# A four-layer graph network kernel: rings of gathered rows in the attention stage, and eleven blocks of slot look-ups moved to the stage before

## The chip, the cores and the metric

One core of a Trainium2 chip runs the whole program. The metric is device time in microseconds for one execution; the time before is the median of three runs. TensorE is called PE, VectorE DVE, ScalarE ACT, GpSimd POOL and SyncE SP. POOL issues the indirect transfers (gathers and scatters by index), SP nearly all others. Each engine runs its own list of instructions strictly in order and waits on semaphores.

## The reference, cut to what matters

The input has 100,000 nodes with 128 values each and 25,000 edges sorted by target. Four graph layers run one after another, each on a normalised, rectified copy of x whose result is added to x. The change touches the second layer, an attention over edges and self loops:

```python
proj = (x @ W_lin.T).reshape(N, H, C)          # H = 4, C = 32
ps, pd = proj[src], proj[dst]
z = leaky_relu(ps + pd, 0.2)
logits = einsum('ehc,hc->eh', z, att) + reduced[:, None] * W_eb[:, 0][None, :]
mx = segment_max(logits, dst)
e = exp(logits - mx[dst])
denom = segment_sum(e, dst)
attn = e / maximum(denom[dst], 1e-12)
out = segment_sum(attn[:, :, None] * ps, dst).reshape(N, H * C) + x @ W_res.T + bias
```

A node that no edge names only meets dense work (a normalisation and a matmul in each layer).

## The kernel before, in words

The program has stages A, N, W, B, C, D, E and F. The edges are handled in 25 blocks of 1000, a block being 125 partitions x 8 tiles. A node that occurs as target or source has a slot; `slot_of` in device memory maps node to slot, and stages after A keep rows by slot. Stages B, C and D also push other nodes' blocks through the four dense layers as filler; that is the `Tick`: four units, called layer 3, 2, 1 and 0 here in the order in which they stand in the code (k = 0 to 3). Unit k = 4 in stage C (`uD`) computes the three products of the next layer for the targets.

Stage B projects the rows and, on POOL, writes `slot_of`: `name_sources`, then `name_leads` (200 scatters, L1307). Then POOL has nothing to do until stage C.

Stage C is the attention (L1405 to L1676). For each block i:

- POOL: `find_slots` gathers the 8 tiles' source slots from `slot_of` into `slot_s` (L1468); `target_rows` gathers the target rows into `pv` (L1461); `source_rows` gathers the source rows into `pu` (L1475). Each is 8 gathers. `pv` and `pu` have one buffer each: the next `pv` waits until ACT has copied the last one to `pv_kept` (`keep_pv`, L1614), and the next `pu` waits until DVE has read the last one in `values` (`s_V`, L1585).
- DVE: `self_logits` (from pv), `logits` (pu + pv, L1528), `maxima` (two scans, L1553), `exponents` (L1564), `values` (L1576), `finish` (L1587), and the filler's `stats`, `coef`, `end` for units 0 to 4.
- PE: `turn_logits` (two halves), `turn_maxima` (L1660), `carry` (L799), three `sums` (L823) that share one PSUM bank, and for each unit `turn` (L515) and `multiply` (L544). Three PSUM banks go round for the products of `multiply`; a product waits until the one three before it has been taken.
- ACT: `norm` (L495), `take_turned` (L531), `std` (L475), `logit_rows`, `keep_pv`, `exponentials`, `keep_carry` (L806), `keep_sums` (L841) and `second` (L1630), which evicts the six products of unit 4.
- SP: loads and stores, among them `move_carry` (L811), a small DMA that puts the carried sums into the last row of V; `sums` of the same block wait for it.

So the data of a block go pu, pv, logits, maxima, exponents, values, carry, move_carry, sums, keep_sums, finish.

The order on each engine is written by hand: `pipeline(..., places=...)` gives each step a number. Its whole part says how many blocks the step lags, its fraction where it stands in the period's list (L400). A place is a rank and no time. The order of `maxima` to `values` on DVE before is: maxima, stats of unit 4, exponents, end of unit 0, coef of unit 4, end of unit 1, values. On POOL it is source_rows(n-2), target_rows(n-1), find_slots(n).

At the start of each stage `prime` (L179) issues one small DMA on POOL for each DMA semaphore, one after the other: three in stage C, two in stage B.

Of the kernel before, what the change touches and what calls it, by code (L numbers as in the profile page):

```python
# [26 lines left out]
ALU = mybir.AluOpType  # L27
# [3 lines left out]
P = 125  # L31
J = 8
B = P * J
C = 128
# [80 lines left out]
def gnn_program(nc, x, src_pt, dst_pt, run_last, run_last_before, run_end_before, dst_next_pt, src_row, dst_row, dst_prev_row,  # L115
# [630 lines left out]

    NAMED = 4
    NAME_AFTER = (3, 7)

# [511 lines left out]
    with ExitStack() as ctx:  # L1261
# [15 lines left out]
        s_2st = [sem(f"stored_part2{n}") for n in range(3)]  # L1277
        s_map, s_lmap = dma_sem(ctx, "B_source_named"), dma_sem(ctx, "B_lead_named")
        tick = Tick(x0, final, s_x0, s_fin, 3)
        uD = Unit("D1", a0b["D"], [("lin1", None, "A"), ("res1", bias3["l1"], "D")],  # L1280
# [124 lines left out]
    with ExitStack() as ctx:  # L1405
# [26 lines left out]
        s_con, s_con2, s_set = sem("att_loaded"), sem("eb_loaded"), sem("constants_set")  # L1432
        s_pu, s_pv, s_slots = (dma_sem(ctx, "C_" + n) for n in ("src_rows", "dst_rows", "slots_fetched"))
        s_dr, s_rl = sem("equalities_loaded"), sem("res_loaded")
        s_lg, s_ls, s_kept = sem("logits_ready"), sem("self_logits_ready"), sem("pv_kept")
        s_lT, s_lgT, s_G, s_R = sem("logits_turned"), sem("logits_row_ready"), sem("maximum_ready"), sem("maximum_turned")
# [15 lines left out]

        def kept_rows(i):

            return pv_kept[:, bass.ds((i % 2) * J, J), :]

        @block.gpsimd
        def _(pool):
            prime(pool)

            def target_rows(pool, i):  # L1461

                if i > 0:
                    wait_sw(pool, s_kept, START + i)
                for j in range(J):
                    gather(pv[:, j, :], proj1[:, :], column(slot_d, i, j)).then_inc(s_pv, 16)

            def find_slots(pool, i):  # L1468

                if i > 0:  # L1470
                    wait_sw(pool, s_slots, FIRST + i * (16 * J))
                for j in range(J):
                    gather(column(slot_s, i, j), slot_of[:, :], column(src_i, i, j)).then_inc(s_slots, 16)

            def source_rows(pool, i):  # L1475

                if i == EIT - 1:
                    wait_sw(pool, s_slots, FIRST + EIT * (16 * J))
                if i > 0:
                    wait_sw(pool, s_V, START + i)  # L1480
                for j in range(J):
                    gather(pu[:, j, :], proj1[:, :], column(slot_s, i, j)).then_inc(s_pu, 16)
            pipeline(pool, 1, [target_rows, find_slots, source_rows],
                     places=(1.5, 0.83, 2.17))

        @block.sync
        def _(sp):
# [15 lines left out]
            def store_parts(sp, i):  # L1503
                for q, to in enumerate((own(self2["D"], i), rows(fwd2, i), rows(bwd2, i))):
# [3 lines left out]
                                                    store_parts, runs.move_carry],  # L1508
                     places=(1.19, 2.06, 0.69, 0.31, 0.81, 1.56, 2.44, 0.94))
            for s_ in (s_fin, s_xst, *s_2st):  # L1510
# [3 lines left out]
        def _(v):  # L1514
# [13 lines left out]
            def logits(v, i):  # L1528

                step = ch["logits"].start(v, i)  # L1530
                v.wait_ge(s_ls, START + i + 1)
                v.wait_ge(s_pu, FIRST + i * (16 * J) + 16 * J)
                step(DV.tensor_tensor(z[:, :, :], pu[:, :, :], kept_rows(i), ALU.add))
                step(DV.scalar_tensor_tensor(out=z[:, :, :], in0=z[:, :, :], scalar=SLOPE, in1=z[:, :, :],
# [6 lines left out]
            def self_logits(v, i):  # L1541
                step = ch["self"].start(v, i)
                v.wait_ge(s_kept, START + i + 1)
                v.wait_ge(s_arg, START + i)

                step(DV.scalar_tensor_tensor(out=zs[:, :, :], in0=kept_rows(i), scalar=SLOPE, in1=kept_rows(i),
                                             op0=ALU.mult, op1=ALU.max))
# [28 lines left out]
            def values(v, i):  # L1576
                v.wait_ge(s_ex, START + i + 1)
                DV.tensor_tensor(heads(V[:, :, 0:C]), heads(pu[:, :, :]), spread(part(ex, 0)), ALU.mult)
                DV.tensor_copy(V[:, :, C:CH], part(ex, 0))
# [7 lines left out]
            def finish(v, i):  # L1587
# [10 lines left out]
                DV.tensor_tensor(heads(mixed[:, :, :]), heads(runs.total[:, :, 0:C]), spread(gd[:, :, :]), ALU.mult)  # L1598
                step(DV.tensor_tensor(heads(zf[:, :, :]), heads(kept_rows(i)), spread(ed[:, :, :]), ALU.mult))
                v.wait_ge(s_rl, START + i * 32 + 32)  # L1600
# [7 lines left out]
                        values, finish],  # L1608
                     places=(1.25, 1.14, 1.81, 1.36, 1.19, 1.92, 1.53, 1.42, 2.03, 2.31, 1.86, 1.69, 0.08,
                             0.47, 0.64, 0.75, 0.97, 1.58))  # L1610

        @block.scalar
        def _(a):
            def keep_pv(a, i):  # L1614
                a.wait_ge(s_pv, FIRST + i * (16 * J) + 16 * J)
                a.wait_ge(s_x2, i + (START - 1))
                AC.activation(kept_rows(i), pv[:, :, :], ACT.Copy).then_inc(s_kept, 1)

            def logit_rows(n):
# [20 lines left out]
            pipeline(a, st.period, st.scalar()  # L1640
                     + [second, logit_rows(0), logit_rows(1), keep_pv, exponentials,
                        runs.keep_carry, keep_first,
                        runs.keep_sums(1), runs.keep_sums(2)],
                     places=(2.46, 2.11, 1.93, 2.59, 2.2, 2.07, 2.76, 2.54, 2.28, 2.89, 2.63, 2.98, 2.8, 2.67,
                             3.33, 1.37, 1.41, 0.5, 1.72, 1.85, 2.02, 2.15, 2.24))

        @block.tensor
        def _(pe):
# [18 lines left out]
            def carry(pe, i):  # L1667
# [4 lines left out]
                        runs.sums(1), runs.sums(2)],  # L1672
                     places=(1.62, 1.32, 1.85, 1.68, 1.91, 1.74, 2.21, 2.03, 2.44, 2.09, 0.5, 0.56, 0.79, 0.97,
                             1.15, 1.26, 1.38))
# [477 lines left out]
```

## Time and profile before

| What | us |
|---|---|
| median of three runs | 5819.66 |
| lowest, highest | 5803.45, 5851.82 |
| profiled execution, its own time | 5825.88 |
| span of the profiled execution | 5824.2 |
| its granted TensorE clock | 0.829 of full |
| busy: PE, DVE, ACT, POOL | 4144.5, 3981.1, 3754.8, 3324.5 |

Busy time counts an engine's instructions without the waits between them. No engine is busy throughout: PE, the busiest, is at 71% of the span, DVE at 68%. The shares are means over stages that differ, so stage C has to be read by itself: from about 2228 us (its first DMA on POOL) to about 3459 us (the first of stage D).

### The profile page before, as it was taken

Reading aid. Unit: us, or ns where it says so; the run is one execution under the profiler, and the core shown is the slowest. Engines: PE = TensorE matmul, PEld = TensorE weight load, DVE = VectorE, ACT = ScalarE, POOL = GpSimd, SP = SyncE. Lnnn points to the kernel's source line nnn. Section 1 sums busy time; section 2 is a strip of 40 time slices with the busy share of each in tenths; the row PEclk is TensorE's granted clock in tenths of the full one; section 3 lists DMA queues with packets and bytes.
Section 4 is the critical chain, followed back from the end, with each engine's and each line's share of the span. In section 5 each row is a group of like instructions: output and inputs, shape, how many; then the busy total and the mean of one; then the engine's idle time right before and its main releaser. Section 6 shows DMA issues by size and latency. Waiting matters only on the chain. (4 is left out here: it accounts for less than half of the span.)

```text
span 5824.2 us, 89306 instructions
## 1 busy us (share of the span) xinstructions
PE 4144.5 (71%) x25979; PEld 3386.6 (58%) x25979; DVE 3981.1 (68%) x12438; ACT 3754.8 (64%) x9030; POOL 3324.5 (57%) x2432
## 2 busy tenths in 40 slices
PE   2777777678888883777777768888888677743332
PEld 2666656567767672666666657776667566632221
DVE  5888888677777773888888867777777677731111
ACT  2777777679888883667667668888888655520000
POOL 4666666122247715777777715656565445558887
PEclk9888888789998996787888879999999877765555
DMA  5777777246568763444444435555555599943332
GB/s 129 211 200 211 206 206 199 78 125 170 160 166 158 162 162 80 102 122 111 108 113 113 121 97 119 128 127 122 118 124 139 119 250 243 244 118 81 80 81 73
DMA packets 710696, 826.75 MB, mean 142 GB/s; under 512 B 215187, under 2 KB 551261, under 8 KB 710212
## 3 DMA queue, kind: packets, MB, share of 16 engines
q1 hardware_dynamic: 478706, 707.58, 44.8%
q0 software_dynamic: 231008, 113.34, 11.3%
q8 instruction: 214, 3.51, 0.3%
q14 instruction: 270, 2.21, 0.1%
q10 hardware_dynamic: 498, 0.11, 0.0%
HBM read 450.88 MB, written 371.83 MB: 141 GB/s over the span
## 5 line engine op out<-in xcount | busy, mean ns | idle before, releaser
L1741 POOL DMA_INDIRECT back_sums<-D_bs,D_idx x200 | 414.7, 2074 | 208.7 <-issue 99.7
L711 POOL DMA_INDIRECT slot_of<-slot_v,once_i x200 | 257.4, 1287 | 424.1 <-DMA slot_of<-slot_v,once_i 363.1
L509 ACT ACTIVATE D_h<-xl,D_off,D_sm 125x128 f32<-125x128 f32 x1200 | 476.8, 482 | 13.5 <-DVE D_off L491 11.8
L711 POOL DMA_INDIRECT out<-E_x4S,E_outs x200 | 287.8, 1439 | 252.7 <-DVE E_x4S L2002 154.7
L706 POOL DMA_INDIRECT D_fu<-fwd,slot_s x200 | 260.3, 1301 | 279.7 <-PE D_T L837 208.4
L803 PE MATMUL F_carry<-F_pu,run_ends 125*9 125x129 f32 x400 | 88.8, 415 | 390.6 <-DMA F_pu<-proj,slot_s 390.6
L2076 DVE TENSOR_SCALAR F_rc<-F_run_total 125x8 f32<-125x8 f32 x25 | 5.8, 233 | 512.9 <-ACT F_run_total L846 512.9
L706 POOL DMA_INDIRECT slot_s<-slot_of,src_i x200 | 320.6, 1603 | 61.9 <-issue 60.7
L509 ACT ACTIVATE A_h<-A_xg,shift,scale 125x128 f32<-125x128 f32 x800 | 318.1, 482 | 58.0 <-PE A_gram L521 34.1
L706 POOL DMA_INDIRECT C_pu<-proj,slot_s x200 | 250.7, 1254 | 178.7 <-DVE C_run_kept L1585 124.7
L706 POOL DMA_INDIRECT A_xv<-x,dst_i x200 | 243.8, 1219 | 167.2 <-issue 163.0
L706 POOL DMA_INDIRECT A_xu<-x,src_i x200 | 250.0, 1250 | 151.0 <-DVE A_a0S L1045 94.3
L527 PE MATMUL D_tp<-ident,D_h 125*128 125x125 f32 x1600 | 248.3, 286 | 118.6 <-ACT D_h L509 118.6
L711 POOL DMA_INDIRECT slot_of<-slot_e,lead_i x200 | 265.2, 1326 | 99.1 <-issue 95.4
L809 ACT ACTIVATE F_run_kept<-F_carry 9x129 f32<-9x129 f32 x25 | 6.7, 269 | 481.8 <-PE F_carry L804 481.8
L527 PE MATMUL C_tp<-ident,C_h 125*128 125x125 f32 x1000 | 167.3, 315 | 190.6 <-ACT C_hT L541 127.0
L706 POOL DMA_INDIRECT C_pv<-proj,slot_d x200 | 265.7, 1328 | 61.0 <-issue 61.0
L803 PEld LDWEIGHTS F_carry<-F_pu,run_ends 125*9 125x9 f32 x400 | 51.3, 133 | 424.2 <-DMA F_pu<-proj,slot_s 358.5
L706 POOL DMA_INDIRECT F_pu<-proj,slot_s x200 | 254.4, 1272 | 61.9 <-issue 57.3
L527 PE MATMUL B_tp<-ident,B_h 125*128 125x125 f32 x1400 | 193.2, 278 | 120.1 <-ACT B_hT L541 95.3
L711 POOL DMA_INDIRECT out<-F_outb,lead_i x200 | 239.6, 1198 | 68.3 <-issue 64.2
L527 PEld LDWEIGHTS D_tp<-ident,D_h 125*128 125x128 f32 x1600 | 186.7, 147 | 155.9 <-ACT D_h L509 132.7
(436 smaller groups left out, 14439.5 us busy)
## 6 DMA issues: line engine op xcount, KB each, us to landing
A_xg<-x SPq DMA_DIRECT2D x100, 448.0 KB
back_sums<-A_zero SPq DMA_DIRECT2D x50, 451.5 KB
D_x<-x SPq DMA_DIRECT2D x50, 448.0 KB
out<-D_final SPq DMA_DIRECT2D x50, 448.0 KB
A_drow<-dst_row SPq DMA_DIRECT2D x25, 492.2 KB
A_srow<-src_row SPq DMA_DIRECT2D x25, 488.3 KB
D_srow<-src_row SPq DMA_DIRECT2D x25, 488.3 KB
E_backD<-back_sums SPq DMA_DIRECT2D x25, 451.5 KB
```

Of the source, the lines that this page charges most:

```text
L509: ins = AC.activation(h[:, j, 0:C], self.u[k].x[:, j, :], ACT.Relu, scale=scale[:, j:j + 1], bias=shift[:, j:j + 1])
L527: ins = PE_.transpose(self.tp[half][:, j * P:(j + 1) * P], h[:, half * HALF + j, 0:C], ident[0:P, 0:P])
L706: return GP.indirect_dma_start(out=to, out_offset=None, in_=table, in_offset=bass.IndirectOffsetOnAxis(ap=index, axis=0))
L711: return GP.indirect_dma_start(out=table, out_offset=bass.IndirectOffsetOnAxis(ap=index, axis=0), in_=of, in_offset=None, bounds_check=lim ...
L803: PE_.matmul(out_, ends[:, j * R:(j + 1) * R], self.values(i)[0:P, j, :], start=j == 0, stop=False)
L809: AC.activation(self.kept[:, :], self.carry_bank[0:R, :], ACT.Copy).then_inc(self.s_kept, 1)
L1741: GP.indirect_dma_start(out=back[:, :], in_=bs[:, n, :], in_offset=None, compute_op=ALU.add, out_offset=bass.IndirectOffsetOnAxis(ap=colum ...
L2076: step(DV.tensor_scalar(rc8[:, :], runs.total[:, :, C], 1.0, None, ALU.max))
```

## The change

`pu` becomes a ring of two buffers and `pv` a ring of three, each buffer with a semaphore of its own. `pv_kept` and ACT's `keep_pv` go; DVE reads `pv` itself. `source_rows(i)` now waits for `values(i-2)`, `target_rows(i)` for `finish(i-3)`. The look-ups of blocks 0 to 10 (88 gathers) move from stage C to the end of stage B's list on POOL, behind `name_leads` and with a wait for their landing. Stage C primes six semaphores, stage B three. All places of stage C are new.

```diff
+    FOUND = 11
@@ stage B, POOL, after name_leads
             pool.wait_ge(s_lmap, FIRST + 16 * T)
+            for i in range(FOUND):
+                for j in range(J):
+                    gather(column(slot_s, i, j), slot_of[:, :], column(src_i, i, j)).then_inc(s_found, 16)
+            pool.wait_ge(s_found, FIRST + FOUND * (16 * J))
@@ stage C
-        pu, pv = tile("pu", [P, J, C]), tile("pv", [P, J, C])
-        pv_kept = tile("pv_kept", [P, 2 * J, C])
+        pu, pv = ([tile(f"{n}{k}", [P, J, C]) for k in range(r)] for n, r in (("pu", 2), ("pv", 3)))
...
             def target_rows(pool, i):
-                if i > 0:
-                    wait_sw(pool, s_kept, START + i)
+                if i >= 3:
+                    wait_sw(pool, s_x2, START + i - 2)
...
             def find_slots(pool, i):
-                if i > 0:
-                    wait_sw(pool, s_slots, FIRST + i * (16 * J))
+                if i < FOUND:
+                    return
+                if i > FOUND:
+                    wait_sw(pool, s_slots, FIRST + (i - FOUND) * (16 * J))
...
             def source_rows(pool, i):
-                if i > 0:
-                    wait_sw(pool, s_V, START + i)
+                if i >= 2:
+                    wait_sw(pool, s_V, START + i - 1)
...
-                step(DV.tensor_tensor(z[:, :, :], pu[:, :, :], kept_rows(i), ALU.add))
+                step(DV.tensor_tensor(z[:, :, :], pu[i % 2][:, :, :], pv[i % 3][:, :, :], ALU.add))
...
-            def keep_pv(a, i):
-                a.wait_ge(s_pv, FIRST + i * (16 * J) + 16 * J)
-                a.wait_ge(s_x2, i + (START - 1))
-                AC.activation(kept_rows(i), pv[:, :, :], ACT.Copy).then_inc(s_kept, 1)
```

The orders that the new places give, one period n of each list (the number behind a step is the block's lag; the filler's and unit 4's steps carry the unit's number, and uN stands for it):

```
DVE  coef u4 (2), end u1 (2), end u2 (2), exponents (1), stats u0 (1), self_logits (0), values (1), coef u0 (1),
     end u3 (2), stats u1 (1), stats u2 (1), coef u1 (1), coef u2 (1), logits (0), finish (1), end u0 (1), stats u4 (1), maxima (0)
PE   multiply u3 (2), carry (1), sums 0 (1), turn u0 (1), sums 1 (1), multiply u4 (2), sums 2 (1), turn u1 (1), turn_logits 0 (0),
     multiply u0 (1), turn_logits 1 (0), turn u2 (1), multiply u1 (1), multiply u2 (1), turn_maxima (0), turn u3 (1), turn u4 (1)
ACT  std u4 (2), turned u2 (2), norm u4 (2), turned u3 (2), exponentials (1), std u0 (1), turned u4 (2), keep_carry (1), norm u0 (1),
     keep_sums 0 (1), std u1 (1), std u2 (1), keep_sums 1 (1), second (2), keep_sums 2 (1), turned u0 (1), norm u1 (1), norm u2 (1),
     logit_rows 0 (0), turned u1 (1), logit_rows 1 (0), norm u3 (1)
POOL target_rows (1), find_slots (0), source_rows (1)
```

In the order before, `multiply u4` stands behind `sums 2` on PE, `second` behind `keep_sums 2` on ACT, and turn u3, turn u4 stand between `carry` and `sums 0`.

## Rows read from the trace of the kernel before

**Rows 1.** Windows, stage C: us, busy of PE, PEld, DVE, ACT, POOL; granted clock; DMA.
```profile
2237.00:3430.00 1193.00, 852.44 (x5120) 702.16 (x5121) 942.49 (x2460) 763.57 (x1719) 837.04 (x600) 0.78 0.41 106
```
**Rows 2.** Tile view of the source rows: DVE's reader, ns min/median/max, first and last start.
```profile
L1533 DVE TENSOR_TENSOR C_z<-C_pu,C_pv_kept x25: 1218/1224/1290, 2288.9 to 3379.1; 125x1024 f32<-125x1024 f32 x25
```
**Rows 3.** Waits in 2350 to 3350 us: who waited, for whom, us in total, times, longest.
```profile
ACT C_pv_kept L1617 <- DMA C_pv<-proj,slot_d: 89.8, 22, 6.7
DVE C_mf L1570 <- PE C_R L1665: 88.9, 22, 6.7
...
DVE xl L670 <- PE C_mm L559: 27.1, 26, 1.9
...
DVE xl L666 <- PE C_mm L559: 17.0, 22, 0.8
...
DVE C_z L1533 <- DMA C_pu<-proj,slot_s: 10.6, 11, 1.3
```
**Rows 4.** Groups by line on POOL, 2350 to 3350 us: busy, mean ns, idle before.
```profile
L706 POOL DMA_INDIRECT slot_s<-slot_of,src_i x171 | 279.7, 1636 | 52.1 <-issue 52.1
L706 POOL DMA_INDIRECT C_pv<-proj,slot_d x176 | 235.1, 1336 | 53.7 <-issue 53.7
L706 POOL DMA_INDIRECT C_pu<-proj,slot_s x176 | 221.1, 1256 | 152.9 <-DVE C_run_kept L1585 106.0 <-issue 46.9
```
**Rows 5.** Timeline of POOL in one block: start us, us, instruction, idle before.
```profile
2724.22 1.20 POOL L706 DMA_INDIRECT C_pu<-proj,slot_s  x1 [4.03 <-DVE C_run_kept L1585]
...
2747.86 2.10 POOL L706 DMA_INDIRECT C_pv<-proj,slot_d  x1 [0.31 <-issue]
```
**Rows 6.** Timeline of ACT around the same block.
```profile
2746.80 0.60 ACT L1636 ACTIVATE C_part<-C_mm 125x512 f32<-125x512 f32 x1 [0.28 <-PE C_mm L559]
...
2754.14 1.06 ACT L1617 ACTIVATE C_pv_kept<-C_pv 125x1024 f32<-125x1024 f32 x1 [3.13 <-DMA C_pv<-proj,slot_d]
2755.11 3.17 ACT L509 ACTIVATE C_h<-xl,C_off,C_sm 125x128 f32<-125x128 f32 x8
2758.18 1.03 ACT L541 ACTIVATE C_hT<-C_tp 128x500 f32<-128x500 f32 x2
```
**Rows 7.** Timeline of PE around the same block, and one later turn.
```profile
2758.89 1.37 PE L527 MATMUL C_tp<-ident,C_h 125*128 125x125 f32 x8 [3.09 <-ACT C_hT L541]
2760.18 1.84 PE L1664 MATMUL C_R<-ident,C_G 4*125 4x4 f32 x8
...
2769.06 1.97 PE L803 MATMUL C_R<-C_V,run_ends 125*9 125x132 f32 x16
...
2771.27 1.08 PE L527 MATMUL C_tp<-ident,C_h 125*128 125x125 f32 x8
...
2774.45 0.94 PE L837 MATMUL C_T<-C_V,C_run_S 126*125 126x132 f32 x6 [0.67 <-DMA C_V<-C_run_kept]
...
2803.76 1.90 PE L527 MATMUL C_tp<-ident,C_h 125*128 125x125 f32 x8 [5.95 <-ACT C_hT L541]
```
**Rows 8.** Timeline of PE: the carry of the block before.
```profile
2726.27 3.21 PE L803 MATMUL C_R<-C_V,run_ends 125*9 125x132 f32 x16
```
**Rows 9.** Timeline of DVE: finish begins, maxima begin, statistics begin.
```profile
2700.94 0.18 DVE L1592 TENSOR_TENSOR C_den<-C_run_total,C_ex 125x32 f32<-125x32 f32 x1
...
2707.11 2.28 DVE L1558 TENSOR_TENSOR_SCAN C_F<-C_apart,C_f_last,C_lgT 4x1000 f32<-4x1000 f32 x1
...
2712.07 1.62 DVE L463 BATCH_NORM_STATS2 C_st<-C_x2b 125x6 f32<-125x128 f32 x8
```
**Rows 10.** Windows: a stretch at low clock (columns as in the stage's window).
```profile
2713.00:2731.00 18.00, 17.48 (x78) 13.91 (x78) 11.40 (x30) 10.49 (x26) 11.61 (x9) 0.56 0.20 41
```
**Rows 11.** Timeline of POOL: end of stage B's list, stage C's first DMA and gather.
```profile
2065.09 1.20 POOL L711 DMA_INDIRECT slot_of<-slot_e,lead_i  x1 [0.30 <-issue]
2228.08 0.57 POOL L182 DMA_DIRECT2D scratch<-slot_v  x1 [161.79 <-POOLq L192]
...
2237.77 1.27 POOL L706 DMA_INDIRECT slot_s<-slot_of,src_i  x1 [1.29 <-DMA scratch<-slot_v]
```

More of the change, by code:

```diff
@@ L1278, in gnn_program @@
         s_map, s_lmap = dma_sem(ctx, "B_source_named"), dma_sem(ctx, "B_lead_named")
+        s_found = dma_sem(ctx, "B_slots_found")
         tick = Tick(x0, final, s_x0, s_fin, 3)
@@ L1432, in gnn_program @@
         s_con, s_con2, s_set = sem("att_loaded"), sem("eb_loaded"), sem("constants_set")
-        s_pu, s_pv, s_slots = (dma_sem(ctx, "C_" + n) for n in ("src_rows", "dst_rows", "slots_fetched"))
+        s_slots = dma_sem(ctx, "C_slots_fetched")
+        s_pu, s_pv = ([dma_sem(ctx, f"C_{n}{k}") for k in range(r)] for n, r in (("src_rows", 2), ("dst_rows", 3)))
         s_dr, s_rl = sem("equalities_loaded"), sem("res_loaded")
-        s_lg, s_ls, s_kept = sem("logits_ready"), sem("self_logits_ready"), sem("pv_kept")
+        s_lg, s_ls = sem("logits_ready"), sem("self_logits_ready")
         s_lT, s_lgT, s_G, s_R = sem("logits_turned"), sem("logits_row_ready"), sem("maximum_ready"), sem("maximum_turned")
@@ L1477, in source_rows @@
                 if i == EIT - 1:
-                    wait_sw(pool, s_slots, FIRST + EIT * (16 * J))
-                if i > 0:
-                    wait_sw(pool, s_V, START + i)
+                    wait_sw(pool, s_slots, FIRST + (EIT - FOUND) * (16 * J))
+                if i >= 2:
+                    wait_sw(pool, s_V, START + i - 1)
                 for j in range(J):
-                    gather(pu[:, j, :], proj1[:, :], column(slot_s, i, j)).then_inc(s_pu, 16)
+                    gather(pu[i % 2][:, j, :], proj1[:, :], column(slot_s, i, j)).then_inc(s_pu[i % 2], 16)
             pipeline(pool, 1, [target_rows, find_slots, source_rows],
-                     places=(1.5, 0.83, 2.17))
+                     places=(1.17, 0.5, 1.83))
         @block.sync
@@ L1508, in _ @@
                                                     store_parts, runs.move_carry],
-                     places=(1.19, 2.06, 0.69, 0.31, 0.81, 1.56, 2.44, 0.94))
+                     places=(2.06, 2.94, 1.31, 0.44, 1.19, 2.69, 3.56, 1.81))
             for s_ in (s_fin, s_xst, *s_2st):
@@ L1542, in self_logits @@
                 step = ch["self"].start(v, i)
-                v.wait_ge(s_kept, START + i + 1)
+                v.wait_ge(s_pv[i % 3], FIRST + (i // 3 + 1) * (16 * J))
                 v.wait_ge(s_arg, START + i)
-                step(DV.scalar_tensor_tensor(out=zs[:, :, :], in0=kept_rows(i), scalar=SLOPE, in1=kept_rows(i),
+                step(DV.scalar_tensor_tensor(out=zs[:, :, :], in0=pv[i % 3][:, :, :], scalar=SLOPE, in1=pv[i % 3][:, :, :],
                                              op0=ALU.mult, op1=ALU.max))
@@ L1577, in values @@
                 v.wait_ge(s_ex, START + i + 1)
-                DV.tensor_tensor(heads(V[:, :, 0:C]), heads(pu[:, :, :]), spread(part(ex, 0)), ALU.mult)
+                DV.tensor_tensor(heads(V[:, :, 0:C]), heads(pu[i % 2][:, :, :]), spread(part(ex, 0)), ALU.mult)
                 DV.tensor_copy(V[:, :, C:CH], part(ex, 0))
@@ L1640, in _ @@
             pipeline(a, st.period, st.scalar()
-                     + [second, logit_rows(0), logit_rows(1), keep_pv, exponentials,
+                     + [second, logit_rows(0), logit_rows(1), exponentials,
                         runs.keep_carry, keep_first,
                         runs.keep_sums(1), runs.keep_sums(2)],
-                     places=(2.46, 2.11, 1.93, 2.59, 2.2, 2.07, 2.76, 2.54, 2.28, 2.89, 2.63, 2.98, 2.8, 2.67,
-                             3.33, 1.37, 1.41, 0.5, 1.72, 1.85, 2.02, 2.15, 2.24))
+                     places=(1.7, 1.39, 1.25, 1.89, 1.75, 1.48, 2.07, 1.8, 1.52, 2.16, 1.98, 2.3, 2.11, 2.02,
+                             2.61, 0.84, 0.93, 1.2, 1.34, 1.43, 1.57, 1.66))
         @block.tensor
```

14 lines of the change are left out of this document (6 added, 8 removed).

## The prediction

> **What bounds the kernel now.** I read the window of stage C first [rows 1]: no engine is busy throughout, DVE is the busiest with 942 of 1193 us, and PE has a granted clock of 0.78. So the stage waits more than it works, and the question is for what. The first instruction of `logits` runs 25 times between 2288.9 and 3379.1 us [rows 2]: (3379.1 - 2288.9) / 24 = 45.4 us a block.
>
> The list of waits over 22 blocks shows where DVE stands idle [rows 3]: 88.9 us for the turned maxima, 27.1 and 17.0 us for products of the filler, 10.6 us for source rows. That is 143.6 / 22 = 6.5 us a block, so DVE's own work with its gaps is 45.4 - 6.5 = 38.9 us. DVE hardly waits for source rows; it waits for PE. ACT in its turn waits 89.8 us for target rows, 4.1 a block.
>
> POOL comes next [rows 4]. Per block its gathers cost 8 x (1.636 + 0.305) = 15.5 us for slots, 8 x (1.336 + 0.305) = 13.1 for pv, 8 x (1.256 + 0.27) = 12.2 for pu: 40.8 in all, and 4.8 of waiting for `values`. So POOL has slack as well, and the 24 gathers by themselves are not the bound.
>
> The timelines close the loop. `values` frees pu and POOL starts at 2724.22; 16 gathers later the last pv is issued, at 2747.86 + 2.10 = 2749.96 [rows 5]. It lands and `keep_pv` starts at 2754.14, with one norm and one eviction behind it on ACT, until 2759.2 [rows 6]. Only then PE can turn that unit, and the maxima stand behind it on PE's list [rows 7], then exponents and `values` on DVE, and POOL again. One buffer for pu, one for pv, and three lists in order make 45 us. The look-ups are not on this loop: they run while POOL would wait anyway.
>
> **What the change removes.** The rings cut that loop: `source_rows(i)` may start two `values` earlier, `target_rows(i)` needs a `finish` three blocks back, and behind either on POOL stand only gathers that are needed a block later. 28 us (with look-ups 40.8) fit into a period with room. `keep_pv`, 1.06 us on ACT [rows 6], goes. The bounds that stay are DVE's 38.9 us, POOL's 40.8 us in the 14 blocks that still look up, and whatever loop the new orders make.
>
> **The look-ups in stage B.** 88 gathers start behind the last lead, at 2065.1 + 1.2, plus some 4 us of landing (as pv above) and one more priming DMA (three take 9.7 us [rows 11], so 3.2): 2073.7. At the unhindered 1.2 + 0.3 they take 132 us and end at 2206; at the 1.94 of stage C [rows 4] 171 us and 2245. Their cover is POOL's idle stretch of 162 us up to 2228.1 [rows 11]. Landing included, the cost is between 0 and 20 us. The busy DMA of stage B argues against the low end, stage C's high mean comes from a store burst of SP in part of the block, so I take 1.7: about 2227, cost 3 us. In stage C the saved 15.5 us in 11 blocks is worth nothing unless POOL binds.
>
> **Start and end of stage C.** Six primings end some 19.4 us after 2228.1 instead of 9.7, but the first rows need 16 gathers instead of 32: 2247.5 + 16 x 1.5 + about 3 = 2274.5 for the first `logits` instead of 2288.9: 14 us gained. At the end the chain from the last `logits` to the last store is as before with `second` later; I take 4 us lost, bounds 0 and 8.
>
> **The new period.** Here I follow the new orders, from the end of `values` (V) to the next. Three pieces:
>
> - V to `finish`. From the start of `carry` to `sums 0` the trace takes 2774.45 - 2769.06 = 5.4 us, with carry, its copy and the small DMA in it; 1.2 more where carry takes 3.21 instead of 1.97 [rows 7, 8]. Before, two turns fill that wait on PE; now nothing does. Then on PE sums 0 (0.94), turn u0 (about 1.0), sums 1 (0.9), then `multiply u4`: six products at the eviction pitch of 0.60 + 0.28 = 0.88 [rows 6], 5.3 us; then sums 2, and on ACT the last eviction and `keep_sums 2`, 1.1. Sum 5.5 + 2.8 + 5.3 + 1.1 = 14.7. `logits` and the rest on DVE take 13 of these, so `finish` waits.
> - `finish` to the end of `maxima`. On DVE 2707.11 - 2700.94 = 6.2, then end u0, which needs a product that on PE stands behind turn u1, which needs norm u1, which on ACT starts only after `keep_sums 2` and one eviction: 0.95 + 3.1 + 0.5 + 0.6 + 2.9 + half an end, 0.7, = 8.7 [rows 6, 7] (the product's 2.9 is two halves of eight matmuls and a bias, an estimate from the pitch 0.88). Statistics 2.3, maxima 2712.07 - 2707.11 = 5.0 [rows 9]. Sum 16.0.
> - `maxima` to V. `turn_maxima` stands behind `multiply u2`, whose second half needs the bank that end u1 frees, which DVE does after the maxima: 0.3 + 0.7 + 1.4 + 1.3 until the maxima are turned (1.84 and more at the low clock [rows 7]). Exponents 0.6, statistics 2.3, `self_logits` three passes of 1.22 [rows 2] and 0.2 = 3.9, `values` 1.6. Sum 12.1.
>
> At full clock the period is 14.7 + 16.0 + 12.1 = 42.8 us, 2.6 below now. But 17 us of it is PE work in series, against some 4 in the old loop, and PE stands idle four times for about 3 us in it: before carry, between carry and sums 0, before turn u1, and before the second half of `multiply u2`.
>
> **What PE's idle time does.** After an idle 5.95 us a turn of eight takes 1.90 us, against 1.08 elsewhere; after 3.09 us 1.37 [rows 7]; and one such stretch stays at a granted 0.56 for 18 us though PE is busy in 17.5 of them [rows 10], mostly the 1.2 GHz level. If sums 0, turn u0, sums 1 and two of the six products run there, the first piece grows by 1.2 + 2.3 + 1.8 = 5.3 to 20.0; the second by up to 2.3, the third by up to 2.3. All slow: 52.7 us. I take less than half of that, as the clock was 0.78 over the stage [rows 1]: 42.8 + 4.2 = 47.0 us.
>
> The Trainium skill, page "TensorE: Matmul & The Clock Gate", section "HAM oscillation — how this bites in real kernels", says that a loop of short matmul bursts with a DMA wait between them is throttled again in each turn, so that each burst starts cold. The slow turn after 5.95 us agrees with it. By that rule the burst behind each of the new waits would be slow, the second rival below; by the rows of short waits (1.37) only part.
>
> **The sum.** 24 x (47.0 - 45.4) = +38; start -14; end +4; stage B +3: +31 us on the profiled execution's own 5825.9, 5857. That execution is 6.2 us above the median, so 5850.
>
> **Rivals.**
>
> - Faster: the clock stays up through the short waits. Speaks for it: 0.67 us of waiting before sums 0 cost nothing. 24 x (42.8 - 45.4) - 7 = -69: 5750. If even `multiply u4` overlaps and POOL's 40.8 binds: 24 x -4.6 - 7 = -117, 5702.
> - Slower: the low clock holds from carry into `multiply u4` in each block, because the two waits around carry follow each other. 20.0 + 17.3 + 12.9 = 50.2, with about half and a third of the growth in the other two pieces; taking off 0.7 for a carry that still runs fast half the time, 49.5: 24 x 4.1 - 7 = +91: 5911. It decides from a period of 48.1 on, 58 us over.
> - The look-ups do not fit into stage B: up to 17 us beyond my 3, in any of the cases; a blur, not a case of its own.
>
> **Numbers.** About 1% (58 us) is what a measurement of this kernel tells from no change; that is a period between 43.3 and 48.1. Forecast, a period near 47: 0.42, all within 1%. Slower rival: 0.30. Faster rival with its second form: 0.28. The range reaches from between the two faster forms, 5710, to just over the slower rival, 5925; outside are POOL's bound with nothing lost and the all-slow period. The likeliest case alone spans 5770 to 5875.
>
> **What would show it.** Right: no wait of POOL's gathers on `values` that delays `logits`; DVE's idle time moved to `finish` (for the kept sums), end u0 and the exponents; PE waiting about 3 us for the small DMA before sums 0, followed by low clock; a period of 45 to 48. Wrong: DVE idle below 3 us a block and a period under 43, or a new wait for pu or pv rows. In stage B the last look-up should be issued near 2222, and stage C's first DMA within 5 us of 2228.

## The result and the profile after

| What | before | after |
|---|---|---|
| median of 6 runs, us | 5820.65 | 5883.53 |
| lowest, highest | 5803.45, 5851.82 | 5877.9, 5894.01 |
| ratio to before, 95% interval | | 1.0103 [1.0074, 1.0132] |
| span of the profiled execution | 5824.2 | 5887.6 |
| its granted TensorE clock | 0.829 | 0.812 |

The changed kernel is 1.0% slower. The tile view splits the 63.4 us of span. It gives the line, the operation, its count, ns (lowest, median, highest), the first and last start. The row of the source rows' first reader, the first instruction of `logits`:

```profile
L1537 DVE TENSOR_TENSOR C_z<-C_pu,C_pv x25: 1219/1222/1271, 2268.0 to 3429.9; 125x1024 f32<-125x1024 f32 x25
```

The row of stage D's sums, whose first start ends stage C, after and before:

```profile
L804 PE MATMUL D_B<-D_fu,run_ends x400: 271/273/422, 3547.8 to 4657.0; 125*9 125x129 f32 x134
```
```profile
L803 PE MATMUL D_B<-D_fu,run_ends x400: 271/273/422, 3487.6 to 4591.7; 125*9 125x129 f32 x134
```

The first `logits` come at 2268.0 instead of 2288.9 [rows 2]: 20.9 us gained. The period is (3429.9 - 2268.0) / 24 = 48.41 us instead of 45.42: 24 x 2.99 = 71.7 lost. From the last `logits` to stage D it takes 117.9 instead of 108.5: 9.4 lost. That makes 60.2 of the 63.4. So the question is the period.

Waits in 2350 to 3400 us (who waited, for whom, us in total, times, longest):

```profile
POOL C_pv L706 <- DVE C_x2b L1609: 199.3, 21, 12.0
...
DVE C_final L670 <- PE C_mm L559: 90.3, 43, 2.4
...
PE C_T L838 <- DMA C_V<-C_run_kept: 53.2, 21, 3.4
...
PE C_mm L556 <- DVE xl L666: 47.5, 21, 2.3
...
DVE C_den L1596 <- ACT C_run_total L847: 41.9, 22, 2.6
...
DVE C_mf L1574 <- PE C_R L1664: 32.7, 21, 1.6
...
DVE C_sm L489 <- ACT C_sm L478: 26.3, 14, 3.2
DVE xl L670 <- PE C_mm L559: 19.0, 21, 1.5
```

The old loop is gone: no wait for rows of pu or pv holds `logits`, POOL waits 199.3 us in the list's first row (for `finish`) and delays nobody, and the wait for the turned maxima, 88.9 before [rows 3], is 32.7. What came in its place: DVE waits for end u0's product (90.3), for the kept sums ahead of `finish` (41.9) and for a few more, by the five DVE rows 210 us in 21.7 blocks, or 9.7 a block against 6.5 before.

The windows (columns as in [rows 1]) of the same 900 us of the kernel after and of the kernel before:

```profile
2400.00:3300.00 900.00, 714.98 (x3851) 588.81 (x3850) 697.04 (x1798) 556.53 (x1267) 543.14 (x394) 0.73 0.41 105
```
```profile
2400.00:3300.00 900.00, 685.48 (x4168) 567.00 (x4167) 750.62 (x1954) 610.29 (x1374) 667.52 (x474) 0.81 0.44 114
```

PE is busier after with fewer instructions in it (3851 against 4168), because its granted clock fell from 0.81 to 0.73. The other engines are less busy: they wait longer.

PE's timeline of one block (start, us, instruction, idle before), from sums 2 of a block to sums 0 of the next:

```profile
2702.08 0.61 PE L838 MATMUL C_T<-C_V,C_run_S 126*125 126x132 f32 x4
2705.69 0.65 PE L527 MATMUL C_tp<-ident,C_h 125*128 125x125 f32 x4 [2.99 <-ACT C_h L509]
2707.22 1.09 PE L527 MATMUL C_tp<-ident,C_h 125*128 125x125 f32 x4 [0.88 <-ACT C_h L509]
2708.10 1.04 PE L1655 MATMUL C_L<-ident,C_lg 125*4 125x125 f32 x4
2709.07 0.68 PE L556 MATMUL C_mm<-bias_l,ones 3*125 3x512 bf16 x1
2709.69 2.07 PE L559 MATMUL C_mm<-W_r,C_hT 128*125 128x128 f32 x8
...
2712.30 2.07 PE L559 MATMUL C_mm<-W_r,C_hT 128*125 128x128 f32 x8
2714.16 1.04 PE L1655 MATMUL C_L<-ident,C_lg 125*4 125x125 f32 x4
...
2719.96 1.14 PE L559 MATMUL C_mm<-W_sum,C_hT 128*125 128x128 f32 x8
...
2736.02 1.97 PE L804 MATMUL C_R<-C_V,run_ends 125*9 125x132 f32 x16 [1.99 <-DVE C_run_kept L1589]
...
2740.55 1.07 PE L838 MATMUL C_T<-C_V,C_run_S 126*125 126x132 f32 x6 [2.25 <-DMA C_V<-C_run_kept]
2741.41 1.87 PE L527 MATMUL C_tp<-ident,C_h 125*128 125x125 f32 x8
```

The granted clock, as windows: from the second half of turn u1 through the products of unit 0, and through `multiply u4`:

```profile
2707.20:2714.20 7.00, 6.98 (x27) 5.14 (x28) 2.92 (x3) 4.43 (x11) 3.21 (x3) 0.50 0.51 139
2744.40:2750.40 6.00, 5.98 (x53) 5.78 (x52) 4.75 (x6) 3.92 (x7) 4.78 (x5) 0.98 0.32 68
```

This block is one of the short ones. The `finish` of 22 blocks starts in the stretch of the waits (2350 to 3400 us). In eight of them the next `carry` takes 1.97 us, as here, and in the other fourteen 3.0 to 3.7, such as this one, which PE began without a wait:

```profile
2587.07 3.69 PE L804 MATMUL C_R<-C_V,run_ends 125*9 125x132 f32 x16
```

DVE's timeline of the block from 2702 us: `finish` begins, end u0 in two halves, the maxima, the exponents, the end of `values`, the next `finish`:

```profile
2703.19 0.19 DVE L1596 TENSOR_TENSOR C_den<-C_run_total,C_ex 125x32 f32<-125x32 f32 x1 [1.59 <-ACT C_run_total L847]
...
2711.86 0.69 DVE L670 TENSOR_TENSOR C_final<-C_mm,xl 125x512 f32<-125x512 f32 x1 [2.40 <-PE C_mm L559]
2714.41 0.69 DVE L670 TENSOR_TENSOR C_final<-C_mm,xl 125x512 f32<-125x512 f32 x1 [1.85 <-PE C_mm L559]
...
2717.27 2.29 DVE L1562 TENSOR_TENSOR_SCAN C_F<-C_apart,C_f_last,C_lgT 4x1000 f32<-4x1000 f32 x1
...
2722.23 0.18 DVE L489 RECIPROCAL C_sm<-C_sm 125x8 f32<-125x8 f32 x1
...
2727.67 0.19 DVE L1574 TENSOR_TENSOR C_mf<-C_R,C_ls 125x32 f32<-125x32 f32 x1 [1.59 <-PE C_R L1664]
...
2735.69 0.27 DVE L1589 TENSOR_TENSOR C_run_kept<-C_run_kept,C_ex 9x128 f32<-9x128 f32 x1
...
2750.87 0.19 DVE L1596 TENSOR_TENSOR C_den<-C_run_total,C_ex 125x32 f32<-125x32 f32 x1 [1.59 <-ACT C_run_total L847]
```

The scan at 2717.27 needs nothing from end u0, but it stands behind it on DVE, and end u0 needs the two products of W_r at half the rate: 2.07 us each, where eight matmuls with W_sum take 1.14. The scan also needs both halves of the turned logits, and the second half is turned at 2714.16, behind the same two products on PE. PE waited 2.99 us ahead of turn u1; the first four turns after it still ran fast (0.65), and what follows (1.09, 1.04, 2.07, 2.07) did not. In all of the 22 blocks the products of unit 0 ran at a granted 0.50 (the 1.2 GHz level), and `multiply u4` at 1.00 but for a little at its edge. The Trainium skill, page "TensorE: Matmul & The Clock Gate", section "A second HAM failure mode: psum-queue depth-cycling", tells of a kernel in which PE idles for short times between groups of matmuls so frequently that the clock goes to and fro between its two levels. The trace agrees: the longest idle time of PE in the list above is 3.4 us, and the granted clock is 0.50 and 0.98 in two stretches of one block and 0.73 in the mean of 2400 to 3300 us.

POOL at the border of the stages: the last look-up, the first priming, the first gather of C:

```profile
2210.21 1.21 POOL L706 DMA_INDIRECT slot_s<-slot_of,src_i  x1 [0.30 <-issue]
2226.66 0.57 POOL L182 DMA_DIRECT2D scratch<-slot_v  x1 [15.23 <-POOLq L192]
...
2241.71 1.27 POOL L706 DMA_INDIRECT C_pv<-proj,slot_d  x1 [1.35 <-DMA scratch<-slot_v]
```

The look-ups fit into stage B with 15.23 us to spare, the landing of the last one included.

### The profile page after: what moved, and what is told of

The parts are those of the page before. It is cut to its first block and busy times, and to the rows that moved or that the text cites. A ratio compares the mean times of both kernels' runs of the same rounds, so it can differ in the third digit from the quotient of the medians.

```text
span 5887.6 us, 89245 instructions
## 1 busy us (share of the span) xinstructions
PE 4261.5 (72%) x25979; PEld 3481.9 (59%) x25979; DVE 3985.2 (68%) x12438; ACT 3734.2 (63%) x9005; POOL 3306.9 (56%) x2436
## 5 line engine op out<-in xcount | busy, mean ns | idle before, releaser
L509 ACT ACTIVATE D_h<-xl,D_off,D_sm 125x128 f32<-125x128 f32 x1200 | 476.8, 482 | 13.1 <-DVE D_off L491 11.4
L706 POOL DMA_INDIRECT C_pv<-proj,slot_d x200 | 290.9, 1454 | 254.9 <-DVE C_x2b L1609 199.3
L509 ACT ACTIVATE A_h<-A_xg,shift,scale 125x128 f32<-125x128 f32 x800 | 318.0, 482 | 56.4 <-PE A_gram L521 32.7
L706 POOL DMA_INDIRECT slot_s<-slot_of,src_i x200 | 271.4, 1357 | 70.2 <-issue 68.4
L527 PE MATMUL C_tp<-ident,C_h 125*128 125x125 f32 x1000 | 225.7, 398 | 96.7 <-ACT C_h L509 96.3
```

What stands on the lines that cost most here:

```text
L509: ins = AC.activation(h[:, j, 0:C], self.u[k].x[:, j, :], ACT.Relu, scale=scale[:, j:j + 1], bias=shift[:, j:j + 1])
L527: ins = PE_.transpose(self.tp[half][:, j * P:(j + 1) * P], h[:, half * HALF + j, 0:C], ident[0:P, 0:P])
L706: return GP.indirect_dma_start(out=to, out_offset=None, in_=table, in_offset=bass.IndirectOffsetOnAxis(ap=index, axis=0))
```

## The experiments

All are compared with the kernel before, run beside them on the same chip, where its median was between 5811.75 and 5820.65 us. The period is worked out as above, from the first and last start of `logits`. With it stands the granted clock of 2400 to 3300 us. Both come from one profiled execution of each kernel, which lies up to 28 us from its median (maxima_freed 28 under it, rings_old_orders 17 under, logits_freed_warm 19 over, lookups_alone 20 over). That is up to 1.2 us a block, so a few tenths of a microsecond between two periods say little.

| Kernel | median us | ratio, 95% interval | first `logits` | period | clock |
|---|---|---|---|---|---|
| before | 5820.65 | 1 | 2288.9 | 45.42 | 0.81 |
| after | 5883.53 | 1.0103 [1.0074, 1.0132] | 2268.0 | 48.41 | 0.73 |
| rings_old_orders | 5709.09 | 0.9817 [0.9774, 0.986] | 2266.9 | 41.64 | 0.81 |
| pu_ring_alone | 5731.88 | 0.9847 [0.9803, 0.989] | 2273.5 | 42.35 | 0.81 |
| rings_old_lookups_in_c | 5745.86 | 0.9865 [0.9823, 0.9907] | 2285.8 | 42.03 | 0.83 |
| lookups_alone | 5790.6 | 0.9948 [0.9924, 0.9972] | 2270.6 | 45.36 | 0.81 |
| rings_lookups_in_c | 5909.93 | 1.0133 [1.0086, 1.0181] | 2302.3 | 48.78 | 0.72 |
| warm_pe | 5845.25 | 1.0045 [1.0026, 1.0065] | 2274.1 | 46.96 | 0.77 |
| second_behind | 5943.15 | 1.0197 [1.015, 1.0244] | 2270.1 | 50.25 | 0.70 |
| maxima_freed | 6004.29 | 1.032 [1.0273, 1.0368] | 2262.5 | 52.56 | 0.69 |
| logits_freed | 5815.03 | 1.0008 [0.9984, 1.0032] | 2265.5 | 45.88 | 0.76 |
| logits_freed_warm | 5762.3 | 0.9914 [0.9888, 0.994] | 2278.9 | 43.87 | 0.90 |

Theory A: rings and early look-ups gain, and the new orders lose more than that. Its rival B: the rings themselves cost (more transfers at once, a later wait), and the orders are harmless.

**rings_old_orders**: all of the change, with the places of stage C as before on the five engines.

```diff
...
             pipeline(pool, 1, [target_rows, find_slots, source_rows],
-                     places=(1.17, 0.5, 1.83))
+                     places=(1.5, 0.83, 2.17))
...
-                     places=(1.42, 1.25, 1.86, 1.64, 1.53, 2.08, 1.69, 1.58, 2.14, 2.47, 2.03, 1.92, 0.31,
-                             0.75, 0.97, 1.19, 1.36, 1.81))
+                     places=(1.25, 1.14, 1.81, 1.36, 1.19, 1.92, 1.53, 1.42, 2.03, 2.31, 1.86, 1.69, 0.08,
+                             0.47, 0.64, 0.75, 0.97, 1.58))
...
```

> The changed kernel with its rings, its semaphores and its moved look-ups, but all five lists of stage C in the orders of the kernel before (without the copy of pv). Theory A (the new orders made a longer chain through PE and ACT; the rings themselves are good): the wait of the exponents for the turned maxima, 4 us a block before, all but goes, DVE's own 38.9 us and POOL's 40.8 us bind, period 40.5 to 43 us against 48.4 in the changed kernel and 45.4 before; with 21 us won at the start and up to 10 lost at the end the time is about 5715, ratio to the kernel before 0.975 to 0.99. Theory B (rings cost by themselves, by transfers that collide or by DVE reading rows as they land): period stays at 46 or more, ratio 1.00 or above.

Measured: period 41.64, 5709.09 us, 1.8% faster than before, and the best of all. Waits in 2400 to 3300 us, DVE's rows:

```profile
DVE xl L670 <- PE C_mm L559: 36.1, 34, 1.9
...
DVE C_mf L1574 <- PE C_R L1663: 25.3, 14, 2.0
...
DVE xl L666 <- PE C_mm L559: 5.2, 8, 0.7
```

That is 66.6 / 21.6 = 3.1 us of waiting a block; DVE's own 38.9 and these make 42.0, against the 41.64 measured. The rings do what they are for. Against this kernel the new orders cost 48.41 - 41.64 = 6.77 us a block, 162 us in 24 blocks. The two medians lie 174 us apart, the two profiled spans 5887.6 - 5690.8 = 196.8. Of the 196.8, beside the 162, 12.4 are the end of stage C: 117.9 us from the last `logits` to stage D, where this kernel takes 3371.7 - 3266.2 = 105.5. About 21 lie behind the start of stage D, where the two kernels do the same. B falls.

**pu_ring_alone**: the kernel before with the early look-ups and two buffers of pu; pv keeps one, and `keep_pv` stays.

```diff
...
-        pu, pv = tile("pu", [P, J, C]), tile("pv", [P, J, C])
+        pu, pv = [tile(f"pu{k}", [P, J, C]) for k in range(2)], tile("pv", [P, J, C])
...
-                if i > 0:
-                    wait_sw(pool, s_V, START + i)
+                if i >= 2:
+                    wait_sw(pool, s_V, START + i - 1)
...
```

> The kernel before with the look-ups moved and a ring of two for the source rows alone; one buffer for pv, its copy on ACT and all orders as before. Theory A (one loop from values over 16 gathers to the copy and back; cutting it at one place is enough): period 41.5 to 43 us, as with both rings; the copy costs ACT 1.06 us a block and nothing in time. Time 5705 to 5745, ratio 0.980 to 0.987. Rival (both single buffers hold the period by themselves): period 44.5 or more, ratio 0.993 or above.

Measured: 42.35 and 5731.88. One more buffer of source rows cuts the loop, as expected; the ring of pv and the missing copy bring little beside it: 0.7 us lie between this period and the last one, and the two ratios' intervals overlap.

**lookups_alone**: the kernel before with the early look-ups and nothing else.

```diff
+    FOUND = 11
...
+            for i in range(FOUND):
+                for j in range(J):
+                    gather(column(slot_s, i, j), slot_of[:, :], column(src_i, i, j)).then_inc(s_found, 16)
+            pool.wait_ge(s_found, FIRST + FOUND * (16 * J))
...
```

> The kernel before with one part of the change alone: the look-ups of blocks 0 to 10 at the end of stage B; one buffer for pu and pv, the copy, all orders as before. Theory A: the look-ups are not on the loop, so the period stays 45.4 us in all blocks; the first logits come 24 us earlier (16 gathers fewer ahead of them), stage B ends where it did. Time about 5797, ratio 0.995 to 0.998. Theory C (POOL's load is a bound): period 2 us or more shorter in the first eleven blocks, ratio 0.992 or below.

Measured: period 45.36, as before; the first `logits` come 18.3 us earlier. Counted from stage C's first DMA, at 2233.6 here and at 2228.1 before, they come 23.8 us earlier, as expected. The time is a little under the expected 5797. The look-ups were not on the loop, and what they give is the start.

**rings_lookups_in_c** and **rings_old_lookups_in_c**: the kernel after, and rings_old_orders, with all look-ups back in stage C.

```diff
-    FOUND = 11
+    FOUND = 0
```

> The changed kernel with no look-up moved: all 200 in stage C, rings and new orders kept. Theory A: POOL has 40.8 us of work in a period of 48.4, so the period stays; the first logits come 24 us later than in the changed kernel. Time about 5905, ratio to the kernel before 1.013 to 1.016. Theory C: period longer by 2 us or more in the first eleven blocks, time 5930 or above.

> Rings with the old orders, but all look-ups in stage C. There the period is 41.6 us and POOL has 40.8 us of work with the look-ups in it. Theory A: the first logits come some 34 us later, as in the changed kernel without moved look-ups, and the first eleven blocks run at the 42.4 us of the later ones instead of 41.2: 12 us more. Time 5750 to 5765, ratio 0.987 to 0.991. Theory C (POOL binds there): period 43 or more in all blocks, ratio 0.994 or above.

Measured: 48.78 and 42.03, each 0.4 over its partner with the early look-ups, and the first `logits` 34.3 and 18.9 us later. The two differ so much because stage C's first DMA comes at 2236.4 and 2220.2, in the partners at 2226.7 and 2225.4. Counted from there the first `logits` come 24.6 and 24.1 us later, as expected of the first kernel. The time of the second is a little under its expected range. Its POOL just binds, by the waits of 2400 to 3300 us:

```profile
DVE C_z L1537 <- DMA C_pu<-proj,slot_s: 12.5, 11, 2.4
```

Of the kernels with both rings only this one lets `logits` wait for source rows in that stretch, 11 times for 12.5 us in all. But 0.4 us in 24 blocks are 9 us, and a large part of these stands at the start, in both kernels: the second `logits` waits for source rows, here in the second kernel and then in the first.

```profile
2324.27 1.23 DVE L1537 TENSOR_TENSOR C_z<-C_pu,C_pv 125x1024 f32<-125x1024 f32 x1 [8.04 <-DMA C_pu<-proj,slot_s]
```
```profile
2340.88 1.23 DVE L1537 TENSOR_TENSOR C_z<-C_pu,C_pv 125x1024 f32<-125x1024 f32 x1 [4.87 <-DMA C_pu<-proj,slot_s]
```

In their partners the second `logits` waits for no rows.

What in the new orders costs 6.77 us? Two candidates: the low clock of PE (theory A1), or that end u0 and what it needs stand ahead of the maxima (A2).

**warm_pe**: the kernel after with 24 matmuls a block that feed nothing, in PE's waiting times: 6 ahead of `carry`, 8 behind it, 10 behind sums 2. They write a bank of PSUM whose logits have been copied.

```diff
+            def warm(pe, i, n):
+                pe.wait_ge(s_lgT, START + i * 2 + 2)
+                for _ in range(n):
+                    PE_.matmul(l_bank[0:C, 0:C], W["self2"][:, :], W["fwd2"][:, :], start=True, stop=True)
+
             def carry(pe, i):
+                warm(pe, i, 6)
                 pe.wait_ge(s_V, START + i + 1)
                 runs.carry(pe, i)
+                warm(pe, i, 8)
...
```

> The changed kernel with matmuls of no use put into three of PE's waits in each block: 6 ahead of carry, 8 behind it, 10 behind the third sum, all into the bank of the turned logits. Theory A (a third of the loss is the lower granted clock after these waits): the granted clock of the stage rises from 0.75 to above 0.85, the products of unit 0 take 2.9 us instead of 5, the period falls from 48.4 to 45 to 46.5, time 5810 to 5850. Theory D (the order alone costs, the clock does not matter): period unchanged or longer by what the added matmuls delay, time 5880 or more.

Measured: clock 0.77 instead of 0.73, where more than 0.85 was expected; period 46.96: 1.45 us of the 6.77 come back though nothing else changed and PE has more to do. The time lies in the expected range, the period a little above its own. The clock is a cause. How large a one this run does not say, since its clock stays below the 0.81 of the old orders and the added matmuls also cost time: PE comes to `carry` late, here 2.9 us behind the end of `values` at 2721.94, where the kernel after took at most 0.4. `values` ends on DVE, and `carry` on PE begins without a wait:

```profile
2721.67 0.27 DVE L1589 TENSOR_TENSOR C_run_kept<-C_run_kept,C_ex 9x128 f32<-9x128 f32 x1
```
```profile
2724.87 2.40 PE L804 MATMUL C_R<-C_V,run_ends 125*9 125x132 f32 x16
```

**second_behind**: `multiply u4` behind sums 2 on PE and `second` behind `keep_sums 2` on ACT, as in the order before.

```diff
-                             2.61, 0.84, 0.93, 1.2, 1.34, 1.43, 1.57, 1.66))
+                             2.66, 0.84, 0.93, 1.2, 1.34, 1.43, 1.57, 1.61))
...
-                     places=(1.56, 1.21, 1.74, 1.44, 1.79, 1.68, 2.03, 1.91, 2.32, 1.97, 0.5, 0.62, 0.85, 1.09,
-                             1.15, 1.26, 1.38))
+                     places=(1.56, 1.21, 1.74, 1.44, 1.79, 1.68, 2.03, 1.91, 2.38, 1.97, 0.5, 0.62, 0.85, 1.09,
+                             1.15, 1.26, 1.32))
```

> The changed kernel with one exchange on two lists: on PE multiply u4 behind sums 2, on ACT second behind keep_sums 2 (as before the change); all else as changed. Theory A (the loop runs through second, norm u1, multiply u0 and end u0): the wait of finish for the kept sums, 1.9 us a block, goes, and the same time comes back as a longer wait of end u0, as norm u1 still stands behind second. Period 47.8 to 48.5 us, against 48.4; time 5865 to 5890. Theory E (sums 2 behind multiply u4 is itself what holds the period): period 46.5 or less, time 5840 or less.

Measured: 50.25, a miss. Its waits in 2400 to 3300 us:

```profile
DVE C_final L670 <- PE C_mm L559: 133.0, 36, 5.7
```

The wait of `finish` is gone from the list, and end u0's grew from 75.6 us in the same 900 us of the kernel after to 133.0, up to 5.7 a time. In the mean of the blocks `finish` comes 1.9 us sooner behind `values` than in the kernel after, the last eviction of `second` 1.5 us later. So the way that holds the block does not run through `finish`, but from `multiply u4` through `second` and norm u1 to end u0, and in PE's list this edit puts sums 2 ahead of that way.

**maxima_freed**: on DVE the maxima ahead of end u0 and the exponents ahead of ends u1 and u2, on PE `turn_maxima` ahead of `multiply u1`.

```diff
-                     places=(1.42, 1.25, 1.86, 1.64, 1.53, 2.08, 1.69, 1.58, 2.14, 2.47, 2.03, 1.92, 0.31,
-                             0.75, 0.97, 1.19, 1.36, 1.81))
+                     places=(1.42, 1.25, 1.98, 1.64, 1.53, 2.08, 1.69, 1.58, 2.14, 2.47, 2.03, 1.92, 0.31,
+                             0.75, 0.97, 1.01, 1.36, 1.81))
...
-                     places=(1.56, 1.21, 1.74, 1.44, 1.79, 1.68, 2.03, 1.91, 2.32, 1.97, 0.5, 0.62, 0.85, 1.09,
+                     places=(1.56, 1.21, 1.74, 1.44, 1.79, 1.68, 2.03, 1.91, 2.32, 1.97, 0.5, 0.62, 0.71, 1.09,
```

> The changed kernel with three steps placed otherwise: on DVE end u0 behind maxima and exponents right behind it, on PE turn_maxima ahead of multiply u1 and multiply u2. Theory A: DVE no longer waits in end u0 (4.2 us a block in the two halves) before the maxima, so the piece from finish to the end of the maxima falls from 19 to about 13.5 us, while the piece to values grows from 13.7 to about 15.5 as ends u1 and u2 now wait for their products; period 43 to 46 us, time 5760 to 5830. Theory B (the rings cost): period 47 or more.

Measured: 52.56, the worst of all. (That it lies over the 47 of theory B says nothing for B: rings_old_orders has the same rings.) Its waits in 2400 to 3300 us, then PE's timeline of one block:

```profile
DVE C_F L1562 <- ACT C_lgT L1621: 65.3, 17, 4.0
```
```profile
2742.25 2.07 PE L559 MATMUL C_mm<-W_r,C_hT 128*125 128x128 f32 x8
...
2744.86 2.07 PE L559 MATMUL C_mm<-W_r,C_hT 128*125 128x128 f32 x8
2746.73 1.04 PE L1655 MATMUL C_L<-ident,C_lg 125*4 125x125 f32 x4
...
2753.60 1.81 PE L1663 MATMUL C_R<-ident,C_G 4*125 4x4 f32 x8 [4.17 <-DVE C_f_diag L1566]
```

I had overlooked that the maxima need both halves of the turned logits, and that the second half stands on PE behind the very products of unit 0 that I took out of their way on DVE. So the maxima waited for them by another road (65.3 us), and PE now waited 4.17 us for the maxima, since `turn_maxima` was put ahead of other work.

**logits_freed**: maxima_freed, and both halves of `turn_logits` right behind sums 2 on PE, both `logit_rows` right behind `keep_sums 2` on ACT. The edit is shown against maxima_freed.

```diff
-                             2.61, 0.84, 0.93, 1.2, 1.34, 1.43, 1.57, 1.66))
+                             2.61, 0.67, 0.68, 1.2, 1.34, 1.43, 1.57, 1.66))
...
-                     places=(1.56, 1.21, 1.74, 1.44, 1.79, 1.68, 2.03, 1.91, 2.32, 1.97, 0.5, 0.62, 0.71, 1.09,
+                     places=(1.56, 1.21, 1.74, 1.44, 1.79, 1.68, 2.03, 1.91, 2.32, 1.97, 0.39, 0.41, 0.71, 1.09,
```

> As maxima_freed (maxima and their turn ahead of end u0 and multiply u0), and now the logits' two turns on PE stand right behind sums 2, ahead of turn u1, and their two copies on ACT right behind keep_sums 2. If the miss of maxima_freed came from the turned logits standing behind multiply u0, then the maxima's wait for the copied logits (65.3 us in 1000, 3.8 a time) falls under 1 a time and the period falls from 52.6 by about those 3 us to 48 to 50, time 5880 to 5940. If the maxima were held by what stands ahead of them on DVE anyway, the period stays at 52 and the time at 6000. If the way through the maxima were all that holds the changed kernel, the period would go under 46.5, time under 5840.

Measured: 45.88, and no time lost against the kernel before. The wait for the copied logits has left the list, and so has end u0's but for 0.2 us; PE waits 0.6 us in all for the maxima instead of 71.7. (That and the 65.3 us of maxima_freed are totals of 900 us, not of 1000.) DVE's waits in 2400 to 3300 us:

```profile
DVE C_den L1596 <- ACT C_run_total L847: 43.5, 20, 3.2
...
DVE xl L670 <- PE C_mm L559: 39.7, 38, 2.0
...
DVE C_sm L489 <- ACT C_sm L478: 22.2, 14, 2.3
```

The four places that differ from maxima_freed are worth 52.56 - 45.88 = 6.7 us a block, twice what I expected of them; the period is even under the 46.5 that I had set for the case that this way is all that holds the changed kernel. It is not all, as the old orders have 41.64. Against the kernel after, all the steps moved give 2.53 of the 6.77 us, with the clock's rise from 0.73 to 0.76 in it.

**logits_freed_warm**: logits_freed with the 24 matmuls of warm_pe, six again ahead of `carry` and eight behind it, but the ten behind the second turn of the logits.

> As logits_freed (period 45.9, granted clock 0.76 from 2400 to 3300 us), with the 24 matmuls a block of warm_pe that feed nothing: 6 ahead of the maxima's turn, 8 behind carry, and 10 behind the second turn of the logits, ahead of turn u1. If what still separates logits_freed from the old orders on the same rings (45.9 against 41.6 us) is in part the low clock, the granted clock rises to 0.80 or more and the period falls by 1 to 2 us, to 44 to 45, time 5765 to 5795. If the new orders hold the rest by the order of the steps alone, the period stays at 45.5 to 46.5, time 5805 to 5830. A period over 46.5 would say that the added matmuls stand in the way themselves.

Measured: clock 0.90, period 43.87, a little under the expected 44 to 45, and so is the time. The clock is worth 2.0 us a block here (the profiled execution took 5781.29, 19 us over the median, so the period is rather too long than too short). So of the 6.77 us, 2.53 come back with the maxima's way around unit 0's products, 2.01 more with the clock, and 2.23 stay. The medians of the four kernels differ by 68.5, 52.7 and 53.2 us in the same order, which is 2.9, 2.2 and 2.2 us a block. At a clock of 0.90 they are hardly PE's rate: rings_old_orders has its 41.64 at 0.81. The waits in 2400 to 3300 us name where DVE now stands:

```profile
DVE xl L670 <- PE C_mm L559: 54.1, 40, 2.0
...
PE C_R L1663 <- DVE C_f_diag L1566: 48.3, 20, 3.2
...
DVE xl L666 <- PE C_mm L559: 24.0, 29, 1.0
```

`finish` no longer waits (1.7 us in all), the ends of units 1 and 2 do: their products stand behind `turn_maxima`, and PE waits 2.4 us a block for the maxima there. Moving that turn back was not tried, so that this is the remaining 2.23 us is argued and not shown. The added matmuls, which keep PE busy for 137.7 of the 900 us, may be a part of it too. Nor were the old places of one engine tried beside the new ones of the others: those lists wait for each other in a circle.

## Why the prediction was nearly right, and where it failed

The median of 5883.53 lies in the range of 5710 to 5925 and 33.5 us over the predicted 5850; it is 8.5 over the end of the likeliest case's own span (5875). By the border drawn there (58 us over, a period of 48.1) the 62.9 us over and the 48.41 fall just into the slower rival's case.

**What bound the kernel: right.** pu_ring_alone cuts the loop that the waits and timelines had shown with one buffer, and lookups_alone leaves its period alone.

**Look-ups in B: right.** The last one was issued at 2210 instead of near 2222, at a pitch of 1.7 us as taken, (2210.21 - 2061.35) / 87, as they began at 2061.35, ahead of the 2073.7 that I had counted for landing and priming. Stage C's first DMA came at 2226.66, within the 5 us. I had counted a cost of 3 us, though my own end of the look-ups, 2227, lay ahead of 2228.1. None is to be seen: that DMA comes between 2221 and 2238 us in the nine kernels with early look-ups, and between 2220 and 2236 in the three without.

**Start: right in kind, 5 us too small.** From stage C's first DMA to the first `logits` it takes 2268.0 - 2226.66 = 41.3 us instead of 60.8: -19.5 where I had -14. Six primings took 2241.71 - 2226.66 = 15.05 us where I had scaled three to 19.4. **End**: +9.4 instead of +4, just over my bound of 8.

**The period: 48.41 instead of 47.0.** This is the term that was mis-sized, 24 x 1.4 = 34 us, as much as the whole miss; the smaller terms nearly cancel. By pieces, in the block shown and in the 22 blocks:

| Piece | at full clock, predicted | block shown | mean of 22 (lowest, highest) |
|---|---|---|---|
| V to `finish` | 14.7 | 2750.87 - 2735.96 = 14.9 | 16.4 (14.9, 18.2) |
| `finish` to end of maxima | 16.0 | 2722.23 - 2703.19 = 19.0 | 19.0 (18.6, 19.0) |
| maxima to V | 12.1 | 2735.96 - 2722.23 = 13.7 | 13.8 (12.8, 14.6) |

The means add up to 49.1; the 48.41 is lower because it takes in the first two distances between `logits`, 34.5 and 46.3. The order of steps that I had followed from the lists held. The failing step is "What PE's idle time does": of a growth of 9.9 at most it took 4.2, and the 22 blocks show 6.3 over the 42.8, in other places.

It put most of the growth, up to 5.3 us, into the first piece, into carry, the sums and `multiply u4`. That piece grew by 1.7. Carry took more than its quick 1.97 in fourteen blocks of 22. Sums 0, turn u0 and sums 1 took 3.9 us instead of 2.8 (1.07 and 1.87 for the first two in the block shown). But `multiply u4` ran at full clock in every block (0.98 in the window above).

The second piece grew by 3.0 where I allowed 2.3 at most: the products of unit 0 ran at 2.07 instead of 1.14 in every block (1.9 us for both halves), and the sum had left out `turn_logits 0`, which stands between turn u1 and them (2709.07 - 2708.10 = 0.97 us to the next instruction). The two are 2.8 of the 3.0. The third grew by 1.7, within its 2.3. That the period still came within 1.4 us of the forecast is partly luck: `multiply u4`, down for up to 1.8, cost nothing more, and unit 0's products with `turn_logits 0` cost 2.8.

Two slips in the working changed no term: with two buffers `source_rows(i)` may start one `values` earlier, not two, and the 16 gathers that I put at 28 us are 13.1 + 12.2 = 25.3.

**The rivals.** The slower one had its price nearly right (49.5) and its place wrong in part: the low clock held carry in fourteen blocks of 22, and `multiply u4` in none. The faster one fell for these orders, as the clock did not stay up. No run has these orders at full clock; logits_freed_warm, nearest to that, has 43.87 at a granted 0.90 with the maxima freed as well. So 42.8 for the orders as they stand was probably too low.

**The signs.** DVE's idle time moved to `finish`, end u0 and the exponents; PE waits for the small DMA ahead of sums 0 (2.5 us a time, forecast about 3); no wait of POOL delays `logits`: all as said. "Low clock behind sums 0" is half right: its six took 1.07 us, turn u0 behind it 1.87, and `multiply u4` ran at full clock. The period, said to lie between 45 and 48, is 0.4 outside.

## What to carry to other kernels

Try a new buffer and a new order one by one: here one more buffer of source rows, with the early look-ups, gave 1.5%, and an order made for it, which looked free because no engine was full, took it all back. In lists that run strictly in order, follow from each long wait of the last result to all its inputs, on all engines, before moving a step: in maxima_freed, the turned logits left behind unit 0's products cost 6.7 us a block. And judge an order by what it does to PE's short idle times too, since the low clock here fell on just the products that others wait for: unit 0's ran at a granted 0.50 in every block.

## What was unexpected of the hardware

Matmuls that feed nothing made the kernel faster: 24 small ones a block raised the granted clock from 0.73 to 0.77 and shortened the block by 1.45 us in warm_pe, from 0.76 to 0.90 and by 2.0 us in logits_freed_warm. And the price of an idle time need not fall on the instruction behind it: in each of the 22 blocks four turns ran in 0.65 us after 2.99 us of waiting, and the next four took up to 1.10, in only two blocks below 0.70. In the kernel before, a turn was slow right behind 5.95 us of waiting [rows 7].

The priming DMAs on POOL are not alike: the six starts follow each other by 4.25, 3.42, 1.86, 1.79 and 1.86 us, so that a count of them scaled from the first three is too high.
